# GpSimd in place of VectorE for the last step of the layer norm during attention

**Profile.** How to read it: one execution, slowest core, us unless ns; L and a number is a source line. 1 busy time by engine, 2 the same in 40 slices (tenths; PEclk the granted TensorE clock), 3 DMA queues, 4 the chain that set the end, 5 groups by cost and what they waited for, 6 DMA issues and landing times. The chain is left out here.

```text
span 439.1 us, 12095 instructions
## 1 busy us (share of the span) xinstructions
PE 408.1 (93%) x4139; PEld 224.6 (51%) x4139; DVE 373.1 (85%) x816; ACT 351.3 (80%) x560; POOL 173.0 (39%) x164
## 2 busy tenths in 40 slices
PE   8899999999999999999999999999979798699993
PEld 6534434444434344343435444434334697699992
DVE  3989799999999999999999999999994488366764
ACT  3999998999889999988998999889973464366661
POOL 8221001340651122335501350660011376678887
PEclk9999999999999999999999999999986899799998
DMA  5288402585085165205803540186042346467640
GB/s 154 49 205 199 121 1 74 124 204 162 1 194 146 49 150 130 62 2 115 222 4 74 141 124 3 37 205 171 1 130 65 97 136 185 136 183 196 204 135 19
DMA packets 33005, 50.60 MB, mean 115 GB/s; under 512 B 5628, under 2 KB 16546, under 8 KB 32945
## 3 DMA queue, kind: packets, MB, share of 16 engines
q1 hardware_dynamic: 25488, 36.51, 33.6%
q10 hardware_dynamic: 5184, 9.05, 7.4%
q0 software_dynamic: 2272, 4.27, 3.0%
HBM read 21.35 MB, written 5.33 MB: 61 GB/s over the span
## 5 line engine op out<-in xcount | busy, mean ns | idle before, releaser
L1048 ACT ACTIVATE prob<-ring 128x1024 f32<-128x1024 f32 x288 | 273.0, 1049 | 25.9 <-PE ring L1237 24.1
L1255 PE MATMUL o_acc<-prob,v_stat 128*32 128x512 f32 (+3 forms) x1536 | 155.7, 500 | 5.7 <-ACT o_sb L1079 3.5
L1237 PE MATMUL ring<-queries,keys 32*128 32x512 f32 (+3 forms) x1536 | 128.8, 384 | 3.7 <-DVE whole_q L658 3.0
L1237 PEld LDWEIGHTS ring<-queries,keys 32*128 32x128 f32 x1536 | 72.1, 185 | 87.3 <-issue 42.1
L712 DVE SCALAR_TENSOR_TENSOR prob<-prob,mask_hi 128x1024 f32<-128x1024 f32 (+1 forms) x80 | 80.7, 1009 | 0.0
L698 DVE TENSOR_SCALAR prob<-prob 128x2048 f32<-128x2048 f32 x64 | 77.5, 1220 | 2.6 <-ACT prob L1048 2.4
L1133 ACT ACTIVATE prob<-ring,b1T 128x128 f32<-128x128 f32 x156 | 44.5, 367 | 40.0 <-PE ring L1350 16.7
L711 DVE TENSOR_SCALAR prob<-prob 128x1024 f32<-128x1024 f32 (+1 forms) x80 | 65.0, 812 | 3.3 <-ACT prob L1048 3.3
L1255 PEld LDWEIGHTS o_acc<-prob,v_stat 128*32 128x32 f32 x1536 | 34.1, 109 | 60.0 <-issue 41.4
L591 POOL DMA_INDIRECT by_expert<-xrow,index x32 | 43.4, 1358 | 49.4 <-DVE index L809 41.8
L572 POOL TENSOR_TENSOR rstd<-var_eps,const 128x4 f32<-128x4 f32 x8 | 17.1, 2135 | 89.9 <-DVE var_eps L757 89.9
(11 more groups left out here) (114 smaller groups left out, 335.0 us busy)
## 6 DMA issues: line engine op xcount, KB each, us to landing
queries<-query_parts SPq DMA_DIRECT2D x60, 256.0 KB, 4.1
v_stat<-in_w ACTq DMA_DIRECT2D x34, 256.0 KB
keys<-key_parts SPq DMA_DIRECT2D x60, 128.0 KB, 2.4
queries<-by_expert SPq DMA_DIRECT2D x39, 66.0 KB
xrow<-in_x_rows SPq DMA_DIRECT2D x8, 264.0 KB, 4.7
xT<-in_x_T SPq DMA_DIRECT2D x8, 256.0 KB, 3.2
v_stat<-in_w SPq DMA_DIRECT2D x5, 256.0 KB
out<-prob,queries POOLq DMA_INDIRECT x39
```

The source lines that it names most:

```text
L1048: act.activation(prob[u % P_SLOTS][:, 2 * half:2 * half + 2, :].rearrange("p h s -> p (h s)"), slot(("score", u, half))[:], ACT.Exp, scale ...
L1237: last = pe.matmul(out[:, j % 2 * QC + off:j % 2 * QC + off + w], keys[hg][r, kt * P:(kt + 1) * P], queries[hg][r, qc, part, QC - w:QC], s ...
L1255: last = pe.matmul(o_acc[j * VW:(j + 1) * VW, QC - w:QC], v_stat[b % 2][:, hg, kt, j, :], prob[u % P_SLOTS][:, j, off:off + w], start=begi ...
```

**Starting point.**

| what | value |
|---|---|
| median of the runs | 440.16 us |
| the profiled execution | 440.83 us, span 439.1 us |
| TensorE (PE) busy | 408.1 us, 93% of the span |
| VectorE (DVE) busy | 373.1 us, 85% |
| ScalarE (ACT) busy | 351.3 us, 80% |
| GpSimd (POOL) busy | 173.0 us, 39% |
| from 80 to 120 us: PE, DVE, ACT, POOL busy | 38.59, 38.76, 37.01, 16.38 of 40 us |
| from 160 to 200 us: PE, DVE, ACT, POOL busy | 38.57, 38.68, 37.45, 15.37 of 40 us |
| last step of the layer norm on VectorE (line 764) | 32 instructions, 11.1 us in all |

**Task.**

```python
# x: (4, 1024, 128); 16 heads, causal attention; 8 experts, d_ff 512
def _layernorm(x, axis=-1, eps=1e-05):
    m = jnp.mean(x, axis=axis, keepdims=True)
    v = jnp.var(x, axis=axis, keepdims=True)
    return (x - m) / jnp.sqrt(v + eps)

scores  = clip(Q @ K.T, -80, 80)                       # per batch and head
weights = softmax(where(causal, scores, -inf) / sqrt(12))
attn    = (weights @ V) @ W_O
x = _layernorm(x + attn)
top = argmax(x @ gate_w.T + gate_b + expert_bias)      # one expert for each row
x = _layernorm(x + relu(x @ w1[top] + b1[top]) @ w2[top] + b2[top])
```

**Change tried.** For seven of the eight half batches, the four `tensor_scalar` instructions (subtract the mean, multiply by the inverse root, 128x128 each) leave VectorE's instruction order and come right behind the power in GpSimd's. The eighth, in the tail, stays on VectorE.

```diff
@@ GpSimd
+            def layernorm(g):
+                q = g % Q
+                pool.wait_ge(rstd_ready, g + 1)
+                for t in range(QT):
+                    x = xrow[q][:, t, 0:D]
+                    last = pool.tensor_scalar(x, x, mean_var[q][:, t, 0:1], rstd[q][:, t:t + 1],
+                                              ALU.subtract, ALU.mult)
+                last.then_inc(normed, 1)
...
                 if step_job(u, "out"):
                     pool.wait_ge(tables_in, 16)
                     inverse_std(step_job(u, "out")[1])
+                    layernorm(step_job(u, "out")[1])
@@ VectorE
                 if step_job(u, "out"):
                     moments(step_job(u, "out")[1])
-                if step_job(u + 2, "turnx"):
-                    layernorm(step_job(u + 2, "turnx")[1])
```

**Estimate beforehand.** TensorE, VectorE and ScalarE were taken as nearly full in attention. 7 x 1.0 us lost, less 2 us won on VectorE and about 1.5 us made up, gave +3.5 us: 443.7 us, range 438.6 to 448.

**After the run.** The edit cost 9.1% of the run time.

The changed kernel takes 478.45 us (median of 10 runs, 475.02 to 482.41); the kernel before takes 438.42 us in the runs beside it. The ratio is 1.0907, with a 95% interval of 1.086 to 1.0954: 9% slower. The profiled execution has a span of 471.7 us against 439.1 us before.

A forecast was written before the change was run, and what follows sets the result against it.

The forecast's parts named there:

- What bounds the stage: In attention TensorE, VectorE and ScalarE are nearly full (38.6, 38.8, 37.0 of 40 us); TensorE waits cost, VectorE time alone little.
- the 10 us that the prediction took away: On VectorE, four instructions of 1.55 us in one job leave, seven times, about 10 us.
- The price of the instruction: On GpSimd, each of the four instructions takes 0.35 us when free, 1.4 us in all, as long as on VectorE.
- GpSimd is held while VectorE clips: GpSimd seems held during VectorE's clips: a cast takes 608 to 4482 ns, and the next clip holds it 1.22 us.
- TensorE waits 1.0 us in the first-half jobs: Rows end near 85.8 us, TensorE transposes at 84.83 us: 1.0 us of wait in each of four jobs.
- The second-half jobs end about when VectorE's did: In the three second-half jobs, GpSimd's four instructions end about when they had ended on VectorE.
- the 2 us to be won there: In the second-half jobs TensorE idled 0.52 us before its transposes, three times; at most 2 us to be won.
- The late casts: In second-half jobs GpSimd's casts slip into the clips; VectorE waits, and gate and rank come about 1 us later.
- About 1.5 us made up in stretches that ScalarE bounds: About 1.5 us of the lost time is regained in stretches that ScalarE bounds, and comes off the sum.

**Why the prediction was wrong.**

**The main cause.** The layer norm's last step makes a block of 4.1 to 6.1 us on GpSimd, behind the power, where VectorE needed about 1.5 us; TensorE (for the rows) and VectorE (for the casts of keys and queries that stand behind the block in GpSimd's order) both wait for its end, and TensorE's clock falls behind most of those waits. The number that shows it: with the same four instructions on GpSimd in each job, but for nobody and at a step where no cast stands behind them, the time was 0.9989 of the kernel before (0.9949 to 1.0029); for nobody but ahead of the casts it was 1.0562; as in the change it was 1.0907. A run with late rows and casts in time was not made, so the share of each of the two waits is not known by itself.

**What bounds the stage: right.** All three engines were nearly full, so a wait of TensorE would cost time and freed time on VectorE little. VectorE was busy 4.2 us less (not the 10 us that the prediction took away, in part because its subtractions for the key parts took 2.4 us more), and the kernel got no faster by it.

**The price of the instruction: the step that failed first.** The prediction said "I estimate 0.35 us for each of the four instructions when free, 1.4 us in all"; the only price of GpSimd that it had beside it was a cast of 128x512 that ran in 608 ns. A run that put the instructions at the end of the kernel, with VectorE idle, measured 785 ns each, 3.14 us for four. In the first-half jobs of the first three batches they took 4.09 us, in the second-half jobs 6.07 us. The Trainium skill, "GPSIMD Engine Reference", section "Elementwise — side-by-side cycle accounting", has GpSimd 1.96 times slower than VectorE in a float32 `tensor_tensor` add of 2048 columns; here it was 785 against 340 ns (VectorE's median before the change), 2.3 times, for 128 columns and two operations with operands from memory. The same section gives a best case of 769 ns for 512 columns; this form took 2.07 us for them.

**GpSimd is held while VectorE clips: right.** The four instructions took 3.14 us with VectorE idle, 4.09 us beside one clip, 6.07 us where VectorE clipped and masked through nearly five of them, with one other product between, and up to 11.04 us in the run that put them at a later step. VectorE's masking and clips lost next to nothing by it: they took 1012 and 1220 ns in that run, 1009 and 1220 ns before. The Trainium skill, "GPSIMD Engine Reference", section "Specifications", says that the interface to SBUF is shared with VectorE and contended by its two-port modes and its instructions with two SBUF inputs; the trace agrees, as GpSimd took 3.14 us alone and 4.09 to 11.04 us beside clips.

**TensorE waits 1.0 us in the first-half jobs: right in kind, too small.** It waited 2.67 us, as the rows came at 86.88 us and not near 85.8 us.

**The second-half jobs end about when VectorE's did: wrong.** GpSimd began at 119.91 us, VectorE worked almost without a break, mostly on clips and masks, until 124.54 us, and the rows came at 125.98 us, 4.7 us after TensorE had reached the transposes. Of the 2 us to be won there nothing came.

**The late casts: right in kind, too small.** The prediction gave them 1 us in each second-half job and none in the others. VectorE waited 2.8 us in a first-half job and 2.0 us in a second-half job, 14.5 us in all. With the rows' wait taken away, this way alone made the kernel 5.6% slower.

**"About 1.5 us made up in stretches that ScalarE bounds": wrong, and the clock was left out.** Nothing was made up: each of the six intervals from one job's power to the next grew, by 2.6 to 7.8 us. Behind five of the seven waits TensorE's granted clock was 0.50, its level of 1.2 GHz, and behind the first of them eight matmuls with V took 1.94 us where they took 1.06 us before. With small matmuls on TensorE through the same waits, the clock stayed at 1.00 behind all seven and the ratio was 1.0443 and not 1.0907. So of the 9%, about 4.4% are the waits and about 4.6%, some 20 us, the lower clock behind them (each ratio is known to about 0.6%). The kernel before already showed the sign: behind waits of 0.89 and 1.31 us in its last job of the stage, its clock was 0.50 and the eight matmuls with V took 1.93 us, twice.

**What to carry to other kernels.**

Before work goes to GpSimd, find the price of that very form, operands and number of operations there; a cast is no measure, as the same size differed by more than three times between a copy (250 ns) and a `tensor_scalar` with two operands from memory (785 ns). Then look not only at who waits for the result but at what stands behind it in GpSimd's fixed order, since that is late too; where neither was the case, the work was free. And where TensorE is nearly full, look at its granted clock behind each new wait: here waits of 2.7 to 5.3 us cost about twice, 4.4% as waits and 4.6% as work at the lower clock.

**What the runs showed of the hardware that had not been expected.**

- The same wait does not always bring the clock down: after 2.7 us of idle time it was 0.50 for the two windows from 88 to 96 us in batch 0 and 1.00 from 182 to 186 us in batch 1. A second trace of the same kernel has the lower level behind the same five of the seven waits. What tells the five from the other two was not tested.
- On GpSimd a `tensor_scalar` of 128x128 cost 785 ns with two operands from memory and 615 ns with two constants: the operands alone are 170 ns. One operation and one constant less saved another 115 ns.
- VectorE can be held as well. Its subtraction for the key parts took 1.07 us where GpSimd cast the queries beside it, and 0.68 us elsewhere. In the kernel before, its layer norm instructions took 340 ns at the median and 634 ns at most, beside a cast, and a clip of 1536 columns took 1.37 us where GpSimd's cast of the queries had begun first, against 0.95 us with GpSimd idle. What holds it was not tested. Two lines of the kernel before, the cast and that clip:

```profile
70.50 1.54 POOL L583 CAST query_parts<-whole_q 128x512 fp32r<-128x512 f32 x1 [0.91 <-DVE whole_q L658]
71.49 1.37 DVE L711 TENSOR_SCALAR prob<-prob 128x1536 f32<-128x1536 f32 x1
```
